# Dealing out the parts of a node layer over six shared passes, and a wait for GpSimd's sum

## The diff under test

The share of each pass becomes 49 parts, one behind each of its 49 turns and none behind a closing turn. The shares before were 66, 70, 44, 38, 48 and 70. Each seam has 8 parts in place of 4, and the stage alone runs 87 blocks in place of 81. In that stage GpSimd makes y0 in the third part of a block, after VectorE has made y3, and no longer in the second. Of the 392 lookups (small gathers on GpSimd) 352 in place of 322 run in the stage alone.

```diff
-ALONE = 81
+ALONE = 87
...
-SEAM_PARTS = 4
-SHARE = {"L1": 66, "L2": 70, "T1": 44, "T2": 38, "LH": 48, "LA": 70}
+SEAM_PARTS = 8
+SHARE = {p: QUADS for p in MERGED}
...
-LOOKS_ALONE = 322
+LOOKS_ALONE = 352
...
     def after(self, p, g):
-        return [self.first[p] + q for q in dealt(SHARE[p], g.c, QUADS + TAIL[p])]
+        return [self.first[p] + q for q in dealt(SHARE[p], g.c, QUADS)] if g.inside(QUADS) else []
...
             def node_part(q):
                 g, part = Turn(q // PARTS - 1), q % PARTS
-                if part == 1 and g.less(-2).inside(BLOCKS):
+                alone = q < PARTS * ALONE
+                if part == (2 if alone else 1) and g.less(-2).inside(BLOCKS):
+                    if alone and g.less(2).inside(BLOCKS):
+                        y3_made.wait(pool, "nodes", g.less(2))
                     make_y0("nodes", g.less(-2))
```

## The program it belongs to

```python
x = layernorm(x + L0(x, edge_attr, edge_index, ...))   # sum of edge attributes at dst, softplus between two products
x = layernorm(x + L1(x, edge_weight, src, dst, ...))   # weighted mean of neighbours, two products
x = layernorm(x + L2(x, w_s, w_n, src, dst))           # relu(x @ w_s + sum of (x @ w_n)[src])
x = layernorm(x + L3(x, edge_index, W1, b1, W2, b2))   # two Chebyshev convolutions, 128 -> 256 -> 128
```

## Baseline

| | |
|---|---|
| median of 3 runs | 4046.8 us (4041.5 to 4048.19) |
| the profiled execution | 4037.99 us, span 4036.2 us |
| busy: TensorE, VectorE | 3197.0 us (79%), 3155.6 us (78%) |
| busy: ScalarE, GpSimd | 2645.0 us (66%), 2564.8 us (64%) |
| nodes alone | about 910 to 1540 us |
| L1, L2 | about 1547 to 1950, 1965 to 2325 us |
| T1, T2 | about 2330 to 2680, 2687 to 3085 us |
| LH, LA | about 3085 to 3420, 3425 to 3765 us |
| LB | about 3768 us to the end |

### One profiled run, no edit

One profiled execution on the slowest core, in us unless ns is written; L12 is line 12 of the kernel. 1 busy time (PEld: TensorE's weight loads), 2 busy tenths in 40 slices (PEclk: granted clock), 3 DMA queues, 4 the chain that ended last, 5 costly groups with the idle time before them and its releaser, 6 DMA issues.

```text
span 4036.2 us, 74433 instructions
## 1 busy us (share of the span) xinstructions
PE 3197.0 (79%) x20774; PEld 2522.5 (62%) x20774; DVE 3155.6 (78%) x12882; ACT 2645.0 (66%) x7801; POOL 2564.8 (64%) x2650
## 2 busy tenths in 40 slices
PE   5689857778999998989888899989998999666100
PEld 2356556666777776777687766657777998555100
DVE  8989969988999998888799954457776887899300
ACT  0067769996777777878677767766665665788300
POOL 6667778756666666666577565545554664666576
PEclk9999989998999999999899999999999999888655
DMA  1066536652222223444354456657876775454332
GB/s 25 5 182 187 171 130 212 213 215 72 70 70 70 69 70 110 133 130 126 105 161 152 129 182 216 212 178 263 271 270 203 227 229 180 142 156 140 110 96 80
DMA packets 326130, 601.51 MB, mean 149 GB/s; under 512 B 71214, under 2 KB 99687, under 8 KB 325722
## 3 DMA queue, kind: packets, MB, share of 16 engines
q1 hardware_dynamic: 249434, 469.25, 34.6%
q0 software_dynamic: 76288, 127.51, 11.4%
HBM read 314.08 MB, written 283.99 MB: 148 GB/s over the span
## 4 chain that ended last, share of the span: by engine, by line
PE 47%; DVE 23%; issue 10%; POOL 9%; ACT 5%; DMA 5%; SPq 0%; POOLq 0%; DVEq 0%; ACTq 0%
PE ps L1560 8%; PE ps L1507 7%; PE ps L1649 6%; PE ps L1627 6%; PE ps L1706 4%; POOL node_put L582 3%; DVE bn L930 3%; PE ps L1741 3%; PE ps L1721 2%; PE ps L1722 2%; DVE agg L1115 2%; DVE bnm L1142 2%; DMA oe<-last_out 2%; PE ps L1666 2%; POOL xin L594 2%
## 5 line engine op out<-in xcount | busy, mean ns | idle before, releaser
L594 POOL DMA_INDIRECT rows<-state,rows_of_src x588 | 557.0, 947 | 340.5 <-issue 155.8
L594 POOL DMA_INDIRECT rows<-lap,rows_of_lap x392 | 371.1, 947 | 302.0 <-PE ps L1666 150.5
L630 POOL TENSOR_TENSOR y<-xin,c0h 128x512 f32<-128x512 f32 x245 | 313.3, 1279 | 234.4 <-DVE bn L930 184.1
L1115 DVE TENSOR_TENSOR_SCAN agg<-same,agg,ps 128x512 f32<-128x512 uint8 x288 | 366.8, 1274 | 99.0 <-PE ps L1666 91.5
L660 POOL DMA_INDIRECT looked<-node_table,look_idx x392 | 372.9, 951 | 110.9 <-issue 99.2
L1627 PE MATMUL ps<-yTc,G02c 128*128 128x512 f32 x784 | 387.1, 610 | 41.4 <-DVE y L1022 40.3
L1649 PE MATMUL ps<-V,hT 128*128 128x128 f32 x3136 | 398.9, 281 | 3.9 <-ACT hT L1342 3.9
L930 DVE BATCH_NORM_STATS2 bn<-y 128x6 f32<-128x128 f32 x1764 | 375.0, 276 | 23.1 <-POOL y L630 23.1
L1560 PE MATMUL ps<-ws_sb,yTb 128*128 128x128 f32 x1960 | 289.9, 294 | 124.2 <-DVE y L1069 119.8
L1649 PEld LDWEIGHTS ps<-V,hT 128*128 128x128 f32 x3136 | 373.5, 195 | 15.7 <-ACT hT L1342 4.7
L1507 PEld LDWEIGHTS ps<-ident,y 128*128 128x128 f32 x1960 | 237.3, 144 | 196.9 <-issue 179.7
(11 more groups left out here) (286 smaller groups left out, 9000.7 us busy)
## 6 DMA issues: line engine op xcount, KB each, us to landing
state_h<-hb SPq DMA_DIRECT2D x98, 512.0 KB, 6.0
xin<-in_x_dram SPq DMA_DIRECT2D x196, 256.0 KB
out_dram<-outb SPq DMA_DIRECT2D x196, 256.0 KB
xe<-state SPq DMA_DIRECT2D x196, 256.0 KB
state<-outb SPq DMA_DIRECT2D x98, 256.0 KB
state<-oe SPq DMA_DIRECT2D x98, 256.0 KB
h_pre<-hb SPq DMA_DIRECT2D x49, 512.0 KB, 3.3
rows<-in_edge_attr_10x_dram SPq DMA_DIRECT2D x48, 320.0 KB, 4.0
```

The lines of the kernel that those rows point to most:

```text
L594: gp.indirect_dma_start(out=dest[:, at, k, 0:width], out_offset=None, in_=table_, in_offset=bass.IndirectOffsetOnAxis(ap=index[:, c:c + 1] ...
L630: gp.tensor_tensor(y0[:, g.b], xin[:, g.r if p == "nodes" else g.b], all4(c0h[:, :]), ALU.add)\
L1115: v.tensor_tensor_scan(t[:, g.b].rearrange("p k d -> p (k d)"), same[:, 512 * g.c:512 * g.c + 512], ps[:, bk, :], t[:, 1 - g.b, 3, P - 1:P ...
```

## A guess before measuring

The prediction took VectorE to bound the stage that the nodes have for themselves. Later sum, cheaper stage parts, idle time filled in passes, bare closing turns and seams summed as 4046.8 - 57 - 4 - 20 + 20 - 10 = 3976 us, range 3935 to 4015.

## Timing with the edit

The kernel now needs 4.1% less time.

The changed kernel takes 3877.2 us (median of 4 runs, 3875.4 to 3882.5), the kernel before 4047.3 us (4 runs). The ratio is 0.9585 with a 95% interval of 0.9568 to 0.9601: 170 us less, where 71 us less were forecast. The profiled execution has a span of 3876.3 us, 159.9 less than before.

What follows compares the result with a forecast made beforehand.

Steps and rivals of the forecast that it cites:

- what binds the nodes alone: Nodes' own stage: VectorE bounds it, busy 584.95 of 585 us; TensorE, busy 541.71, needs 7.15 us a block.
- what the later sum is worth: Nodes' own stage: GpSimd's sum after y3 brings a block from 7.72 to 7.0 us, 57 us less over 81 blocks.
- The reading behind it: Nodes' own stage: VectorE and GpSimd share SBUF access when VectorE reads two operands there; 929 ns instead of 147.
- At 2.57 us each this is nearly neutral.: Parts moved from L1, L2 and LA to other passes, the stage alone and seams: almost no change at 2.57 us each.
- the forecast's price: Every moved part, wherever it stands, counted at 2.57 us, a third of a 7.72 us block.
- The idea: Passes bound by TensorE or transfers: an extra part fits partly into VectorE's idle time, about 20 us less.
- The other terms: Stage alone: 18 parts, 4 us less; bare closing turns: 20 us more; seams: four new parts fill waits, 10 us less.
- The strongest way to the other side: Seams stall 12 us in each of six, closing turns expose 20, blocks take 7.6: 4129 us, milder 4060; slower 0.07.

## Looking back

### Why the prediction missed

**The main cause of the outcome.** The kernel became 170 us faster for two reasons. With only the parts dealt anew, and GpSimd's sum left where it was, the kernel took 3929.6 us, 116.5 less; with only the sum moved it took 3986.6 us, 59.5 less. The larger gain is that no turn of a shared pass has two parts any more: the passes L1, L2 and LA, in which 41 of 144 turns had two parts, became 189.7 us shorter between their first and last scans, with 41 parts fewer there. That the smaller number alone does not bring it is shown by the changed kernel with the same 49 parts in each of these passes, but two behind every second turn: 4093.4 us, 216 more, and slower than the kernel before. Number and evenness were changed together in the changed kernel; at VectorE's 2.3 us of work a part, 41 parts are some 96 us, so that about half of the 189.7 is work that left and half stops (an estimate).

**Held: what binds the nodes alone, and what the later sum is worth.** The prediction had VectorE as the bound, an offset instruction of 929 ns held up by GpSimd's sum where a like one takes 147, and a block at 7.0 us in place of 7.72, since TensorE would come close to the bound. Measured: the offset at 0.15 us, the block at 7.04 us, TensorE busy for 546 and VectorE for 547 of 550 us. For the sum alone 57 us were forecast and 59.5 measured, of which 58.3 are VectorE's busy time. The reading behind it, that a VectorE instruction with two operands in SBUF can't run beside GpSimd's sum and one that reads PSUM and one tile can, stands: the 73 offsets that met the sum in that stage took 0.95 us each, and in the new place, beside a bn_stats and an instruction that reads PSUM and one tile, nothing is longer. The Trainium skill says the same in "SBUF — State Buffer", section "Who interferes with whom": a VectorE instruction with two SBUF inputs contends with a GpSimd instruction that reads SBUF, since its second input comes through a read interface that the two share. It calls the shared port pair an exclusive lock. The trace agrees: the 929 ns are the rest of a 1.27 us sum, not a slower offset.

**Failed: "At 2.57 us each this is nearly neutral."** This step priced every moved part at what a part costs in the nodes' own stage. It summed the moves to 14 us less; the dealing alone brought 116.5. Two terms were wrong, both the same way, and they are told here by where the parts stood: of the 59 parts that L1, L2 and LA gave up, 41 left the stretches between their first and last scans and 18 the closing turns, and T1, T2 and LH got 23 more between their scans and have six fewer behind them.
- Parts that leave the turns of L1, L2 and LA: 41 x 2.57 = 105 us by the forecast's price, 189.7 measured, 4.6 us each. A turn with one part took 5 to 7 us there and one with two 7.5 to 12.6. The price of a second part is not its work alone (VectorE's is 2.3 us) but also a stop in the middle. In the passes the node parts have fewer PSUM banks: the third product and the next block's second product use one bank, so TensorE waits until VectorE has read it, at the end of its third part and behind the pass's scan; in one such turn TensorE stood for 5.96 us. Behind that stop its granted clock was 0.50 for 3.4 us, and eight products took 2.05 us in place of 1.13. Moving parts by one turn in the kernel before, so that only a second and a third part ever met, took 62 us off. Giving the products banks of their own in L2 and LA took 26.5 us off, and turns with a third and a first part fell from 9.9 to 8.0 and from 11.0 to 8.6 us. In the kernel with two parts behind every second turn the same banks took 60 us off. L1 has no bank free, and a second limit: its own ring of product, copy, sum and next product takes 5.9 us with no part at all, so that the first part costs 0.2 us (6.1 us a turn) and the second 5.6 (11.7).
- Parts that come to the turns of T1, T2 and LH: 23 x 2.57 - 20 = 39 us by the forecast's prices, 10.6 measured, 0.5 us each. The idea was right (TensorE or the transfers bound these passes, and VectorE has time), the size too small.

The other terms held better. With the dealing alone the stretch from the first y3 to L1's first scan grew by 57.4 us for 22 parts more, 2.6 us each. In the five crossings between passes and behind the last scan, where 20 more seam parts stand but 24 fewer behind the passes' last scans, the forecast's prices give -4 x 2.57 + 20 - 10 = 0 us; measured were 7.9. A part there is not free: the three crossings with two parts more, behind T1, T2 and LH, grew by 7.3 to 7.8 us each, and the two with two parts fewer, behind L1 and L2, shrank by 8.9 and 2.9.

Where it could have been seen: the trace of the kernel before showed 119.8 us in which TensorE waited for y3 ahead of the second product, in 47 waits. Of these 15, with 65.8 us, stood in turns of L1, L2 and LA with a third and a first part, 4.4 us each; waits of this kind remain in the changed kernel, 68.1 us in 42, and the longest is 2.9 us in place of 6.0. I read the pass by its average rate, in which cheap turns at 5.5 us and dear ones at 11 look like one turn at 6.7, and never looked at one turn with two parts.

**The strongest way to the other side** was that eight seam parts would stall for GpSimd's late sums, 12 us in each seam, and that TensorE would take 7.6 us a block. Neither came: the five crossings together grew by 10.9 us, and blocks took 7.04 us.

**What stays open.** With two parts behind every second turn the banks explain L2's extra time nearly whole (309.6 to 278.6 us, 275.4 with one part a turn) and more than half of LA's; what is left in LA was not pinned down. In the kernel before the shared banks of L2 and LA are shown for 26.5 us, and the meeting of parts that use the same bank for 62, which holds much of the 26.5; the rest of the 189.7 us was not taken apart further. The clock's part was not tested by a run. L1, L2 and LA had the lower level for 134 us before, 82 in the changed kernel and 223 in the one with two parts behind every second turn; by the 2.05 us against 1.13 that is at most 23 of the 189.7 us and 63 of the 216 (estimates). L1 and L2 also had 35 lookups each before and 20 after, which no run separates from the dealing; LA has none in either and lost 74.8 us all the same. L1's ring was read from the timeline and from its waits (118.1 us for ScalarE's copy with two parts behind every second turn, 10.3 in the changed kernel), but no run broke it.

### What to carry to other kernels

When side work is dealt over the turns of a pass, price it by turn and not by average: sort the turns by what stands behind them and compare their times; a gap far above the busiest engine's work is a stop, and the wait that ends it names the resource. Give every turn the same small piece. Where two engines hand PSUM banks back and forth, pieces that use the same bank should not come back to back, since the wait stands in the middle of an in-order queue, both engines lose by it, and TensorE's clock can fall to its lower level behind it. And a tiny instruction with a long time is worth a look at what GpSimd is doing just then; starting GpSimd a little later, beside instructions that read PSUM, was worth 59.5 us here.

### What the hardware showed that I had not expected

- In the shared passes of the kernel before 11 of the 118 offsets met GpSimd's sum and took 1.36 us on average. Four of them took 1.62 to 1.96, which is longer than the sum itself (1.28). In the one below, from LA, the offset starts 0.59 us before the sum's recorded start and ends with it:

```profile
3540.58 1.28 POOL L630 TENSOR_TENSOR y<-xin,c0h 128x512 f32<-128x512 f32 x1
...
3539.99 1.90 DVE L1056 SCALAR_TENSOR_TENSOR off<-mv,rs 128x4 f32<-128x4 f32 x1
```

  Six small VectorE instructions of that kernel and twelve of the changed one began before a sum's recorded start, by 0.65 us at most, and ended with the sum; all of them began while an indirect DMA of GpSimd was under way just ahead of it. The indirect DMA alone does not hold them: the 211 small instructions of the same kind and shape that ran beside an indirect DMA and no sum in the kernel before took 0.24 us at most. So the hold goes with the sum behind it; why it begins before the sum's record is open.
- The sum did not leave the passes with the even dealing, it met others. With one part a turn only 1 of 111 offsets met a sum, but in L2 of the changed kernel 8 of 16 instructions that make tmpv and 7 of 46 that make offm did, each four columns with both operands in SBUF, most of them at 1.6 to 1.7 us:

```profile
L1044 DVE SCALAR_TENSOR_TENSOR tmpv<-ssum,mv 128x4 f32<-128x4 f32 x16 | 13.1, 819 | 0.0
```

- Two parts behind every second turn of L1, L2 and LA, with not one instruction more, cost 216 us: 5.6% of the kernel by order alone.
